# Biases folded into the query, key and value weights, output and feed-forward weights centred, in a one-core transformer layer

### What does this kernel compute?

```python
def attn(x):                              # x: (32, 256, 128), already LN'd
    Q = einsum('btd,hkd->bthk', x, W_Q) + b_Q
    K = einsum('btd,hkd->bthk', x, W_K) + b_K
    V = einsum('btd,hkd->bthk', x, W_V) + b_V
    A = softmax(einsum('bqhk,bshk->bhqs', Q, K) / sqrt(64))
    return einsum('bqhk,hdk->bqd', einsum('bhqs,bshk->bqhk', A, V), W_O) + b_O
def ffn(x):
    gate = softmax(x @ gate_w.T)                       # 8 experts
    t = einsum('nh,erh->ner', x, lora_U)               # rank 16
    return x @ weight.T + einsum('ne,eor,ner->no', gate, lora_V, t) / 16
x = x + LN(attn(LN(x)))
x = x + LN(ffn(LN(x)))
```

### What does the change do?

Setup, once, on chip: each row of the query, key and value weights gets its mean over the 128 features taken off and its bias put on as the mean (diagonal matrices of the biases made on GpSimd, products with a matrix of 1/128 on TensorE, sums on VectorE). As a layer-normed token sums to zero, one is then added to every feature of it, and the projection brings the bias by itself. W_O, its bias, `weight`, `lora_V` and `lora_U`/`gate_w` are centred, so that `y` and `z` have mean zero and x1 needs no mean taken off. In the loop the bias terms go, two 256-wide operations become one 512-wide, `y` is used straight from PSUM, x1 is not normalised before its projections (the scale enters the gate, and the epsilon of the last norm is scaled), `tg` is not copied, and the additions of epsilon move from VectorE to GpSimd. The order of all four engines' bodies is written anew; VectorE's loop lags by two sequences where it lagged by three. The number of matmuls and transposes in the loop stays.

```diff
 # TensorE, setup (eight pieces of 256 or 512 columns)
+def weight_means(n, cols, bank, dst):
+    nc.tensor.matmul(bank[:, dst], mean_w[:, :], diag(n, cols), start=True, stop=False)
+    nc.tensor.matmul(bank[:, dst], neg_mean_w[:, :], stage[n][:, cols],
+                     start=False, stop=True).then_inc(mean_projected, 1)
 def scores(b, p, free0, free1):
...
+    if first(b) and p == 0:
+        pe.wait_ge(mean_folded, len(MEANS))
 # GpSimd, setup: 3 x 1024 columns of diagonals, W_O centred (1024 columns)
+def diagonals(n, column, pair, end):
+    nc.gpsimd.tensor_tensor(diag(n, ...), ident (broadcast), bias[:, column + pair:column + end] (broadcast),
+                            ALU.mult).then_inc(diag_ready[n], 1)
 # VectorE, setup
+def fold_means(first_piece, end):
+    for count in range(first_piece, end):
+        n, cols, bank, src = MEANS[count]
+        dve.wait_ge(mean_projected, count + 1)
+        nc.vector.tensor_tensor(stage[n][:, cols], stage[n][:, cols], bank[:, src],
+                                ALU.add).then_inc(mean_folded, 1)
 # ScalarE, loop
 def xt_high(b):
-    nc.scalar.copy(xt_hi[:, :], extra_ps[:, 0:T])
+    nc.scalar.activation(xt_hi[:, :], extra_ps[:, 0:T], ACT.Identity, bias=one[:, 0:1])
 def qk_hi(b, p):
-    nc.scalar.activation(q_hi[n][:, :], qk_ps[p % 2][:, 0:T], ACT.Identity, bias=bias[:, B_Q + p:...])
-    nc.scalar.activation(k_hi[n][:, :], qk_ps[p % 2][:, T:2 * T], ACT.Identity, bias=bias[:, B_K + p:...])
+    nc.scalar.copy(qk_hi_sb[p % N_QK][:, :], qk_ps[p % 2][:, :])
 def attention_hi(b, group):
-    for n, pair in enumerate((2 * group, 2 * group + 1)):
-        last = nc.scalar.activation(o_hi[:, pair, :], o_ps[:, n * T:(n + 1) * T], ACT.Identity, bias=...)
+    nc.scalar.copy(o_hi[:, 2 * group:2 * group + 2, :], o_ps[:, :])
 # VectorE, loop
 def ln_stats(ln, src, count):
...
-    nc.vector.tensor_scalar(var_eps[ln][:, :], mean_var[ln][:, :, 1], EPS, None, ALU.add)
 def qk_lo(b, p):
-    nc.vector.scalar_tensor_tensor(q_lo[n][:, :], qk_ps[p % 2][:, 0:T], bias..., q_hi..., ALU.add, ALU.subtract)
-    nc.vector.scalar_tensor_tensor(k_lo[n][:, :], qk_ps[p % 2][:, T:2 * T], bias..., k_hi..., ALU.add, ALU.subtract)
+    nc.vector.tensor_tensor(qk_lo_sb[n][:, :], qk_ps[p % 2][:, :], f32(qk_hi_sb[n][:, :]), ALU.subtract)
 # attention_lo: two 256-wide operations become one 512-wide, in the same way
-def copy_y(b): nc.vector.tensor_copy(y[:, :], extra_ps[:, 0:T])
 def residual_x1(b):
-    ln_apply(LN_Y, y, y)
-    nc.vector.tensor_tensor(x1[:, :], y[:, :], x_tiles(b), ALU.add)
+    for j in range(NT):
+        last = nc.vector.scalar_tensor_tensor(tile(x1, j), tile(extra_ps, j), rstd[LN_Y][:, j:j + 1],
+                                              x_tile(b, j), ALU.mult, ALU.add)
-def norm_x1(b): ln_apply(LN_X1, x1n, x1)
-def copy_tg(b): nc.vector.tensor_copy(tg, extra_ps[:, 0:NT * TG])
 def apply_gate(b):
-    for j in range(NT):
-        last = nc.vector.tensor_scalar(gate[:, j, :], gate_exp[:, j, :], gate_inv[:, j:j + 1], None, ALU.mult)
-    for j in range(NT):
-        last = nc.vector.tensor_tensor(tile(u, j)..., tg[:, j, 0:E * R]..., gate[:, j, :]..., ALU.mult)
+    for j in range(NT):
+        last = nc.vector.scalar_tensor_tensor(tile(u, j)..., extra_ps[:, j * TG:j * TG + E * R]...,
+                                              gate_inv[:, j:j + 1], gate_exp[:, j, :]..., ALU.mult, ALU.mult)
 # GpSimd, loop
 def ln_rstd(ln, count):
+    nc.gpsimd.tensor_tensor(var_eps[ln][:, :], mean_var[ln][:, :, 1], eps[:, :] or z_eps[:, :], ALU.add)
     nc.gpsimd.tensor_tensor(rstd[ln][:, :], var_eps[ln][:, :], neg_half[:, :], ALU.pow)
+    if ln == LN_X1:
+        nc.gpsimd.tensor_tensor(z_eps[:, :], var_eps[ln][:, :], eps[:, :], ALU.mult)
 def norm_z(b):
-    nc.gpsimd.tensor_tensor(tiles(z), tiles(z), per_tile(mean_var[LN_Z][:, :, 0]), ALU.subtract)
 # all four bodies: the order of the calls is new; on TensorE, for one, the first of the loop
 transpose_xn(i)
-scores(i - 1, 6)
-transpose_probs(i - 1, 5, 1)
+probs_v(i - 1, 2)
+probs_v(i - 1, 3)
+transpose_probs(i - 1, 4, 1)
 project_qk(i, 0)
```

More of the change, by code:

```diff
@@ L74, in transformer_layer @@
         neg_half = sb("neg_half", [P, NT])
+        eps = sb("eps", [P, NT])
+        mean_w = sb("mean_w", [P, P])
+        neg_mean_w = sb("neg_mean_w", [P, P])
+        one = sb("one", [P, 1])
+        w_o_mean = sb("w_o_mean", [P, PAIRS])
+        ffn_mean = sb("ffn_mean", [P, 2])
         x_all = sb("x_all", [P, B * NT * D])
@@ L80, in transformer_layer @@
         xt_lo = sb("xt_lo", [P, T], F32R)
[L81 to L84, removed]
+        qk_hi_sb = [sb(f"qk_hi{n}", [P, 2 * T], F32R) for n in range(N_QK)]
+        qk_lo_sb = [sb(f"qk_lo{n}", [P, 2 * T], F32R) for n in range(N_QK)]
         v_sb = sb("v_sb", [P, NT, H * DH])
@@ L191, in x_tiles, with x_tile, diag @@
             return x_all[:, bass.ds(b * (NT * D), NT * D)]
+        def x_tile(b, j):
+            return x_all[:, bass.ds(b * (NT * D) + j * D, D)]
         every, early, late = slice(0, PAIRS * P), slice(0, 2 * P), slice(2 * P, PAIRS * P)
+        MEANS = (
+            ("q", slice(0, 256), st_ps[0][0], slice(0, 256)),
+            ("k", slice(0, 256), st_ps[0][1], slice(0, 256)),
+            ("v", slice(0, 512), st_ps[1][0], slice(0, 512)),
+            ("v", slice(512, 1024), st_ps[1][1], slice(0, 512)),
+            ("q", slice(256, 512), o_ps, slice(0, 256)),
+            ("q", slice(512, 1024), st_ps[0][0], slice(0, 512)),
+            ("k", slice(256, 512), st_ps[1][0], slice(0, 256)),
+            ("k", slice(512, 1024), st_ps[0][1], slice(0, 512)),
+        )
+        diag_home = {"v": 1, "q": 2, "k": 3}
+        def diag(n, cols):
+            half = probs[diag_home[n]][cols.start // HALF][:, :, :].rearrange("p j s -> p (j s)")
+            return half[:, cols.start % HALF:(cols.stop - 1) % HALF + 1]
         def head_rows(h):
@@ L244, in transpose_xn @@
                 transpose_tiles(extra_ps, xn).then_inc(x_transposed, 1)
+                if first(b):
+                    for n in "qk":
+                        pe.wait_ge(diag_ready[n], 1)
+                        pe.wait_ge(early_loaded[n], 16)
+                    for piece in MEANS[0:2]:
+                        weight_means(*piece)
             def project_qk(b, p, free):
@@ L262, in project_qk @@
                 last.then_inc(qk_projected, 1)
+                if first(b) and p == 0:
+                    pe.wait_ge(diag_ready["v"], 2)
+                    pe.wait_ge(w_loaded["v"], 16)
+                    for piece in MEANS[2:4]:
+                        weight_means(*piece)
+                if first(b) and p == 1:
+                    pe.wait_ge(mean_folded, 4)
+                    for n, pieces in (("q", MEANS[4:6]), ("k", MEANS[6:8])):
+                        pe.wait_ge(diag_ready[n], 3)
+                        pe.wait_ge(w_loaded[n], 16)
+                        for piece in pieces:
+                            weight_means(*piece)
+                if first(b) and p == 3:
+                    pe.wait_ge(mean_folded, len(MEANS))
+                    pe.wait_ge(ffn_rows_centred, 1)
+                    nc.tensor.matmul(o_ps[:, 0:D + TG], mean_w[:, :], ffn[:, F_W:F_W + D + TG],
+                                     start=True, stop=True)
+                    nc.tensor.matmul(o_ps[:, D + TG:D + TG + 1], mean_w[:, :], bias[:, B_O:B_O + 1],
+                                     start=True, stop=True).then_inc(ffn_means_projected, 1)
             def project_v(b, quarter, free):
@@ L282, in scores @@
                 n = p % N_QK
-                terms = ((q_hi[n], k_hi[n]), (q_hi[n], k_lo[n]), (q_lo[n], k_hi[n]))
+                if first(b) and p == 0:
+                    pe.wait_ge(mean_folded, len(MEANS))
+                q_hi, k_hi = qk_hi_sb[n][:, 0:T], qk_hi_sb[n][:, T:2 * T]
+                q_lo, k_lo = qk_lo_sb[n][:, 0:T], qk_lo_sb[n][:, T:2 * T]
+                terms = ((q_hi, k_hi), (q_hi, k_lo), (q_lo, k_hi))
                 for j in range(NT):
@@ L309, in probs_v @@
                     after(pe, *free)
+                if first(b) and p == 0:
+                    pe.wait_ge(ffn_ready, 1)
                 cols = slice(p % 2 * T, (p % 2 + 1) * T)
@@ L369, in _ @@
             pe.wait_ge(constants_ready, 1)
+            pe.wait_ge(means_ready, 1)
             def body(i):
@@ L448, in body @@
[L448 to L451, removed]
             run(pe, 2, body)
@@ L465, in xt_high @@
                 after(act, v_projected[3], b)
-                nc.scalar.copy(xt_hi[:, :], extra_ps[:, 0:T]).then_inc(xt_hi_ready, 1)
+                nc.scalar.activation(xt_hi[:, :], extra_ps[:, 0:T], ACT.Identity,
+                                     bias=one[:, 0:1]).then_inc(xt_hi_ready, 1)
                 if first(b):
-                    weight_hi("v", every, w_loaded, w_hi_ready)
+                    weight_hi("v", every, 4, w_hi_ready)
             def qk_hi(b, p):
```

(85 more changed lines are left out.)

388 lines of the change are left out of this document (190 added, 198 removed).

### Where does the old version spend its time?

How to read it: one execution, slowest core, us unless ns; L and a number is a source line. 1 busy time by engine, 2 the same in 40 slices (tenths; PEclk the granted TensorE clock), 3 DMA queues, 4 the chain that set the end, 5 groups by cost and what they waited for, 6 DMA issues and landing times.

```text
span 1253.8 us, 33748 instructions
## 1 busy us (share of the span) xinstructions
PE 1200.7 (96%) x10496; PEld 967.9 (77%) x10496; DVE 1124.9 (90%) x3305; ACT 1039.4 (83%) x3465; POOL 712.7 (57%) x805
## 2 busy tenths in 40 slices
PE   5999999999999999999999999999999999999994
PEld 4777787777787787887778787778887777887773
DVE  6799999999999999999999999999999999999993
ACT  6888888888888888889888888888889888889881
POOL 2456655666655666655666555666555566556552
PEclk9999999999999999999999999999999999999997
DMA  6000000000000000000000000000000000000000
GB/s 209 1 2 6 6 4 0 4 4 4 4 4 0 4 4 4 4 3 1 4 4 4 4 0 4 4 4 4 4 0 4 4 4 4 4 0 4 4 5 9
DMA packets 9925, 10.96 MB, mean 9 GB/s; under 512 B 816, under 2 KB 9392, under 8 KB 9904
## 3 DMA queue, kind: packets, MB, share of 16 engines
q1 hardware_dynamic: 9904, 10.70, 2.6%
HBM read 6.50 MB, written 4.19 MB: 9 GB/s over the span
## 4 chain that ended last, share of the span: by engine, by line
PE 63%; DVE 25%; issue 7%; POOL 3%; ACT 1%; DVEq 1%; DMA 0%; POOLq 0%; ACTq 0%
PE o_ps L313 15%; PE st_ps L287 14%; PE st_ps L297 13%; DVE neg_max L684 7%; DVE y L644 4%; PE qk_ps L259 3%; PE qk_ps L261 3%; PE qk_ps L260 3%; POOL probs L894 3%; DVE probs_t L696 3%; PE extra_ps L238 3%; DVE stats L631 2%; PE extra_ps L273 2%; PE extra_ps L274 2%; PE extra_ps L275 2%
## 5 line engine op out<-in xcount | busy, mean ns | idle before, releaser
L894 POOL TENSOR_TENSOR probs<-probs,inv_sum 128x512 f32<-128x512 f32 x512 | 529.7, 1040 | 490.8 <-DVE inv_sum L691 490.8
L494 ACT ACTIVATE probs<-st_ps,neg_max 128x256 f32<-128x256 f32 x1024 | 475.7, 478 | 20.0 <-DVE neg_max L684 15.5
L684 DVE TENSOR_REDUCE neg_max<-st_ps 128x2 f32<-128x512 f32 x512 | 337.5, 679 | 25.6 <-PE st_ps L287 22.9
L297 PE MATMUL st_ps<-ident,probs 128*128 128x128 f32 x2048 | 294.2, 279 | 13.6 <-POOL probs L894 13.5
L297 PEld LDWEIGHTS st_ps<-ident,probs 128*128 128x128 f32 x2048 | 223.5, 141 | 74.5 <-issue 36.5
L313 PE MATMUL o_ps<-probs_t,v_sb 128*64 128x256 f32 x2048 | 256.3, 387 | 0.1
L502 ACT COPY probs_t<-st_ps 128x512 f32<-128x512 f32 x256 | 151.4, 592 | 79.9 <-PE st_ps L297 79.7
L494 ACT ACTIVATION_READ_ACCUMULATOR probs<-st_ps,neg_max 128x1 f32 x1024 | 212.5, 208 | 0.0
L313 PEld LDWEIGHTS o_ps<-probs_t,v_sb 128*64 128x64 f32 x2048 | 132.9, 136 | 73.3 <-issue 5.5
L287 PE MATMUL st_ps<-k_hi,q_hi 64*128 64x256 f32 x1024 | 174.5, 329 | 13.2 <-DVE probs_t L696 6.3
L696 DVE COPY probs_t<-st_ps 128x512 f32<-128x512 f32 x256 | 173.8, 679 | 11.8 <-PE st_ps L297 11.7
(11 more groups left out here) (90 smaller groups left out, 2341.3 us busy)
## 6 DMA issues: line engine op xcount, KB each, us to landing
out<-x_all SPq DMA_DIRECT2D x32, 128.0 KB, 1.7
x_all<-in_x SPq DMA_DIRECT2D x1, 3840.0 KB, 17.5
stage_v<-in_w_v SPq DMA_DIRECT2D x1, 512.0 KB, 4.5
stage_o<-in_w_o SPq DMA_DIRECT2D x1, 512.0 KB, 6.9
stage_q<-in_w_q SPq DMA_DIRECT2D x1, 384.0 KB, 4.9
stage_k<-in_w_k SPq DMA_DIRECT2D x1, 384.0 KB, 5.8
x_all<-in_x SPq DMA_DIRECT2D x2, 128.0 KB, 3.3
ffn<-in_ffn_w SPq DMA_DIRECT2D x1, 196.0 KB, 7.0
```

Of the source, the lines that this page charges most:

```text
L297: last = nc.tensor.transpose(st_ps[p % 2][h][:, s * T + j * P:s * T + (j + 1) * P], probs[p % N_PROBS][h][:, j, s * P:(s + 1) * P], ident[ ...
L494: last = nc.scalar.activation(probs[n][h][:, j, :], st_ps[p % 2][h][:, j * T:(j + 1) * T], ACT.Exp, bias=neg_max[n][h][:, j:j + 1], accum_ ...
L684: nc.vector.tensor_reduce(neg_max[p % N_PROBS][h][:, :], st_ps[p % 2][h][:, :].rearrange("p (j s) -> p j s", j=NT), AX.X, ALU.max, negate= ...
L894: nc.gpsimd.tensor_tensor(probs[n][h][:, :, :], probs[n][h][:, :, :], inv_sum[n][h][:, :].unsqueeze(2).to_broadcast([P, NT, T]), ALU.mult) ...
```

### How fast was the old version?

| | before |
|---|---|
| time, median of 3 | 1256.75 us (1256.18 to 1256.93) |
| profiled execution, its time / its span | 1255.58 us / 1253.8 us |
| TensorE matmul (PE) busy | 1200.7 us, 96% |
| VectorE (DVE) busy | 1124.9 us, 90%, 3305 instructions |
| ScalarE (ACT) busy | 1039.4 us, 83%, 3465 instructions |
| GpSimd (POOL) busy | 712.7 us, 57%, 805 instructions |
| chain that ended last | PE 63%, DVE 25%, issue 7%, POOL 3%, ACT 1% |
| granted TensorE clock | 0.99 |

### Faster or slower?

The kernel now needs 2.8% less time.

| | before | after |
|---|---|---|
| time, median of 4 | 1256.47 us | 1221.88 us (1218.4 to 1223.91) |
| ratio, 95% interval | | 0.9724 (0.970 to 0.9748) |
| span of the profiled execution | 1253.8 us | 1220.0 us |
| one sequence in the loop | 37.78 us | 36.37 us |
| first scaled probabilities start | 20.0 us | 35.1 us |

One sequence in the loop is the mean distance between starts of the ScalarE copy `yt`, of which there is one for each sequence, without the distances at either end (the last is shorter, 29.1 us before and 26.5 after, as the pipeline runs empty). The last three lines give the account of the 33.8 us between the spans: the start is 15.0 us later, the stretch from first to last `yt` is 44.7 us shorter (1162.3 to 1117.6), and the rest behind it 4.1 us shorter (22.2 to 18.1).

The account below looks back on a forecast made before the run. The prediction took TensorE to bound the kernel, with VectorE close behind. From 1256.75 us it took off 35 us of regained waiting and added 6 us of setup, giving about 1228 us, with 1212 to 1247 us 8 times in 10.

Parts of the forecast that it names:

- faster was the likely side: Whole kernel: faster by over 0.2% had chance 0.86, within 0.2% 0.04, slower by over 0.2% 0.10.
- two terms: The loop's regained TensorE waiting, 32 x 1.1 = 35 us off, and the setup's charge, 6 us on.
- TensorE sets the pace: In the loop TensorE is busy 36.41 of 37 us, with VectorE close behind at 34.16 and ScalarE at 31.54.
- the change can win only the time that it stands waiting: In the loop TensorE's work is left alone, so only its waits, estimated at 1.2 to 1.5 us a sequence, can go.
- about 1.1 us of waiting a sequence come back: In TensorE's loop, relieved neighbours and redone orders win back 1.1 us a sequence, 32 x 1.1 = 35 us.
- twelve wide operations in place of twelve pairs: Eight query-key pairs and four attention groups save about 3.2 us a sequence on VectorE and 4.8 on ScalarE.
- VectorE's total: In the loop, wide operations and dropped copies, normalisations and epsilon additions bring VectorE to about 28.5 us of 37.
- charged the setup 6 us: Before the loop, diagonals and centring take 8.3 us on GpSimd, then VectorE folds; 6 us is charged after hiding.
- part of the setup hide behind loads and projections: At the start, some of the setup's 8.3 us of GpSimd work overlaps loads and projections, leaving 6 us charged.
- way to end slower: In the loop, longer GpSimd chains ahead of transposes: no waits regained, 0.2 us a sequence lost, 1269 us with setup.

### Why was the prediction right in its end and wrong in its sizes?

The time of 1221.88 us lies in the forecast range of 1212 to 1247 us, 6 us under the forecast of 1228, and faster was the likely side. The point came that near by luck: two terms were too small with opposite signs. The loop and its end gave 48.8 us where 35 were forecast, and the start came 15.0 us later where 6 were charged.

- The forecast said that TensorE sets the pace, and that the change can win only the time that it stands waiting. The first half held: TensorE's share of the chain rose from 63% to 82%, and after the change its busy time fills 149.77 of 150 us in the loop. The second half failed. Time also went from TensorE's own stream, without a wait: the distance between starts where one kind of matmul follows another takes 7.11 us of a sequence at its shortest values before and 6.25 after, because the new order has 40 such changes instead of 44. About half of that comes back, as the four starts now lie within a kind and take 0.12 us each.

- The forecast had about 1.1 us of waiting a sequence come back, out of 1.2 to 1.5 lost, 35 us in all. Where one kind of matmul follows another, TensorE's starts lay 1.04 us a sequence above their shortest distances before and 0.36 after, so 0.7 us of waiting came back there. Yet the loop gave 1.41 us (37.78 to 36.37), 44.7 us from the first to the last sequence's `yt`, and the end another 4.1 us, which the forecast left out (with the old order kept and the other engines relieved, 3.7 of it came too, so it doesn't need the new order).

- The main cause of the gain, shown by runs, is that relief of VectorE and ScalarE frees TensorE's waits. With the old order kept and VectorE and ScalarE relieved nearly as in the change (the biases and some of the normalising left out for it), a sequence took 37.10 us, 0.69 less, and TensorE's waiting at changes fell from 1.04 to 0.25 us. That part is the mechanism of the forecast, which had sized it at 1.1 us. More than half of it was one wait: the reciprocals that GpSimd's scaling needs stood behind the normalisation of `y` on VectorE, 2.07 us after the ones before them and 1.66 with the steps fused, and the transposes came 0.43 us sooner. The other 0.72 us comes with the new order and the last 1.2 us of relief on VectorE (30.8 to 29.6 us a sequence); some 0.4 of it is the fewer changes of kind, which the forecast left out, and how the rest divides isn't shown. The order is no gain by itself: with VectorE's old load, put back as idle operations, it took 39.60 us a sequence and 1322.84 us in all, a size that holds for where those operations were placed. The gain is relief that frees waits, and an order that only a relieved VectorE can serve.

- The forecast had twelve wide operations in place of twelve pairs save 12 x 0.27 us on VectorE and 12 x 0.4 on ScalarE. Widening alone in the old kernel took off 2.0 and 2.3 us, not 3.2 and 4.8. Two adjacent operations of 473 ns filled 0.86 us, as they overlap; means of single operations were added up as if they did not. VectorE's total was closer, 29.6 of 36.4 us where 28.5 of 37 was forecast. In the old order the widening was worth 0.18 us of a sequence's time; undone in the new order, it cost 0.61.

- The forecast charged the setup 6 us, for the diagonals on GpSimd. It cost 15.8 us: without it the kernel took 1206.12 us, and the loop was the same. The wrong term is the engine. The diagonals ran from 3.1 to 10.4 us, and only the first two, 1.19 us, stood on the chain of work that ended last; what filled it were the products with the 1/128 matrix on TensorE, 1.7 us of links from 8.1 us on and 10.6 us from 14.3 to 25.7 us. Of these, 1.6 us is due to a granted clock of 0.50 from 14.3 to 17.6 us. These are plain fp32: one product of 512 columns took two matmul records and 0.86 us at a granted clock of 1.00, where the loop's fp32r product of 512 columns takes 0.23. The forecast charged TensorE nothing for them. The Trainium skill, "FP8 and Floating Point Precision", TensorE Precision Notes, has true fp32 as four passes through the array; 0.86 against 0.23 agrees.

- The forecast let part of the setup hide behind loads and projections. Little did. Two smaller pieces came on top, neither in the forecast: ScalarE's table load of 1.28 us stood at 10.39 us on the chain, where before it ran at 0.74 us while data was loading, since ScalarE's first operation now waits for folded weights. And the first normalisation on VectorE took 2.05 us for two operations that took 0.60 before, while GpSimd was making diagonals.

- The forecast's way to end slower was that longer GpSimd chains (epsilon addition, power, then scaling) leave the waits in place, at 1269 us. It came in small. Once a sequence the transposes of the probabilities start 0.33 us after the last query-key product, where 0.12 is the shortest, as GpSimd's scaling stands behind the epsilon addition, the power and the normalisation of the next `xn`. That is 0.2 us a sequence, over half of the waiting that is left, and GpSimd's share of the chain rose from 3% to 7%. With the epsilon additions on GpSimd and the old order kept, all such starts lay 0.12 us apart, so it is the new order that brings this wait. The waits that went were larger. A time near 1269 us did come with three query-key projections moved between the score groups (1271.42 us), by waits for the copies that free the score banks and by more changes of kind.

### What carries over to other kernels?

When one engine is the limit, count two things in its stream, from start to start: what lies above the shortest distance for each kind of change (waits, which relief elsewhere can free), and the changes themselves (which only another order can). Tune the order again after a relief, and don't carry an order over to another load: here the new order was 0.7 us a sequence better with VectorE at 29.6 us (30.8 in the old order), 0.1 better at 31.0, and 1.8 worse with the old load, put back as idle operations. Price one-off setup by the chain of its first 40 us, on every engine and in the data type it runs in, and keep it off the engine that limits the kernel.

### What did the hardware show that was not expected?

- Two adjacent VectorE or ScalarE operations of the same kind overlap by about 0.1 us: 473 ns each, 0.86 us for two on VectorE, and 0.85 us for two of 493 on ScalarE.
- TensorE's start-to-start distances between kinds were the same in every kernel to within a few ns when nothing was waited for: 205 ns from a 128-row query-key product to a 64-row score, 117 between query-key products, 309 from `probs_v` to whatever came next (transposes, projections or values).
- VectorE's normalisation of 128x128 took 344 ns in a setup where GpSimd was still, and 2.05 us for two beside GpSimd's diagonals. In the loop before, the same form took from 498 to 1076 ns for `y`, next to GpSimd's scaling. The Trainium skill, "GPSIMD Engine Reference", Specifications, has GpSimd's SBUF interfaces shared with VectorE, with contention in a 2-port mode or with two SBUF inputs. The trace shows the slowing beside GpSimd; which of VectorE's modes ran, no run here shows. With the old order kept, the addition fused in and `y` read from its copy in SBUF, the step took 626 to 1122 ns; with `y` read straight from PSUM, in the kernel after, 342 to 351 ns.
